# Shared-expert chunks spread over 14 iterations, a reciprocal root between two sets of scatters, an early table load and a reordered end

### What does this kernel compute?

```python
def layernorm(x): return (x - mean(x)) / sqrt(var(x) + 1e-5)
def geglu(x, w1, w2, w3): return gelu(x @ w1) * (x @ w2) @ w3      # 128 -> 512 -> 128

q = layernorm(x) @ Wq.T + bq;  k = ctx @ Wk.T;  v = ctx @ Wv.T + bv
x = x + softmax(q @ k.T / sqrt(128)) @ v @ Wo.T + bo
n = layernorm(x)
e = argmax(n @ Wg, axis=-1)                   # one of 8 experts for each token
x = x + geglu(n, w1s, w2s, w3s)               # shared expert: every token
x = x + geglu(n, W1[e], W2[e], W3[e])         # routed expert: the token's own
```

### Which lines change?

The 52 shared-expert chunks that ran four an iteration in iterations 2 to 14 run by a table `QUOTA`: four in iterations 2 to 11, three in 12 to 15. The 16 weight halves go two an iteration for four iterations and one for eight (`HALVES`). One group more is late (`LATE` = 4), and its `down` and `accumulate` move behind the loop. The lists of late groups are scattered two iterations after their attention, and the last `rstd2` stands ahead of the last set of scatters. An `Exp` of one column stands ahead of the exponentials. Behind the loop the tail's order is new: the pad addresses come right after the count, the first tile's weights are copied before the wait for the lists, and its parts are made before the last accumulation. At the end all inner products come before the output is read, in two reads, and the last stores go from two queues. `stage` moves in SBUF, so that `w12_t` no longer lies over it. The loops of the vector and tensor engines are changed as ScalarE's, from four fixed places to `chunks(i)`, with `down` and `accumulate` only for groups that aren't late.

```diff
...
-LATE = 3
+LATE = 4
...
+QUOTA = (0,) * 2 + (4,) * 10 + (3,) * 4
+HALVES = (2,) * 4 + (1,) * 8 + (0,) * 4
...
+
+
+def chunks(i):
+    first = sum(QUOTA[:i])
+    return range(first, first + QUOTA[i])
+
+
+def halves(i):
+    first = sum(HALVES[:i])
+    return range(first, first + HALVES[i])
...
-            stage = [eb(f"stage{i}", [P, G * ROW]) for i in range(STAGES)]
...
+            warm = eb("warm", [P, 1])
...
+            stage = [eb(f"stage{i}", [P, G * ROW]) for i in range(STAGES)]
...
-        tcmp = sg[1][0:1, 0:TILES * E].rearrange("p (c e) -> p c e", e=E)
-        tskip = sg[1][0:1, TILES * E:2 * TILES * E].rearrange("p (c e) -> p c e", e=E)
+        tcmp = xn[0][0:1, 0:TILES * E].rearrange("p (c e) -> p c e", e=E)
+        tskip = xn[1][0:1, 0:TILES * E].rearrange("p (c e) -> p c e", e=E)
...
-        y_at = 2 * F + RING * 2 * ROW
-        y_part = spent[:, y_at:y_at + LATE * G * D]
+        y_part = spent[:, 0:LATE * G * D]
...
             for i in range(NG):
                 if i + 2 < NG:
                     load_x(i + 2)
-                load_half(i)
-                if i + 2 < NG:
                     load_ctx(i + 2)
+                for n in halves(i):
+                    load_half(n)
...
             for r in range(RING):
                 sp.wait_ge(scattered[r], 32 * ((TILES - r + RING - 1) // RING))
-            late = slice((NG - LATE) * G, NG * G)
-            sp.dma_start(y_part.rearrange("p (b d) -> p b d", d=D), out_v[:, late, :]).then_inc(T.y_read, 16)
-            sp.wait_ge(T.y_based, 1)
-            done = slice((NG - LATE) * G, (NG - 1) * G)
-            sp.dma_start(out_v[:, done, :], y_part[:, 0:(LATE - 1) * G * D].rearrange("p (b d) -> p b d", d=D)
+            cut = (LATE - 1) * G * D
+            first, last = slice((NG - LATE) * G, (NG - 1) * G), slice((NG - 1) * G, NG * G)
+            sp.dma_start(y_part[:, cut:].rearrange("p (b d) -> p b d", d=D), out_v[:, last, :]).then_inc(T.y_read, 16)
+            sp.wait_ge(T.y_read, 16)
+            sp.dma_start(y_part[:, 0:cut].rearrange("p (b d) -> p b d", d=D), out_v[:, first, :]).then_inc(T.y_read, 16)
+            sp.wait_ge(T.y_based, 2)
+            sp.dma_start(out_v[:, first, :], y_part[:, 0:cut].rearrange("p (b d) -> p b d", d=D)
                          ).then_inc(T.y_stored, 16)
-            for j in range(G):
-                sp.wait_ge(T.last_out, j + 1)
-                at = ((LATE - 1) * G + j) * D
-                sp.dma_start(out_v[:, (NG - 1) * G + j, :], y_part[:, at:at + D]).then_inc(T.y_stored, 16)
-            sp.wait_ge(T.y_stored, (G + 1) * 16)
+
+            def store(j, n):
+                at = cut + j * D
+                sp.wait_ge(T.last_out, j + n)
+                sp.dma_start(out_v[:, (NG - 1) * G + j:(NG - 1) * G + j + n, :],
+                             y_part[:, at:at + n * D].rearrange("p (b d) -> p b d", d=D)).then_inc(T.y_stored, 16)
+
+            store(0, 2)
+            store(3, 1)
+            sp.wait_ge(T.y_stored, 4 * 16)
...
                     to_lists(i - 4)
                 if i >= 1:
                     rstd2(i - 1)
-                split(i)
+                if i >= 2 and is_late(i - 2):
+                    to_lists(i - 2)
+                for n in halves(i)[0:1]:
+                    split(n)
                 if i + 2 < NG:
                     rstd1(i + 2)
                     norm1(i + 2)
                 if i >= 1:
                     number_rows(i - 1)
-            to_lists(NG - 4)
+                for n in halves(i)[1:]:
+                    split(n)
+            to_lists(NG - 2)
             rstd2(NG - 1)
             number_rows(NG - 1)
-            to_lists(NG - 3)
-            to_lists(NG - 2)
             to_lists(NG - 1)
...
             for i in range(NG):
-                a, s = i - 1, i - 2
-                ffn = 0 <= s < NG - LATE
+                a = i - 1
                 evac_keys(i)
                 evac_x(i)
-                if ffn:
-                    gelu(NK * s)
-                    gelu(NK * s + 1)
+                for n in chunks(i)[0:2]:
+                    gelu(n)
                 evac_values(i)
-                if ffn:
-                    gelu(NK * s + 2)
+                for n in chunks(i)[2:3]:
+                    gelu(n)
+                nc.scalar.activation(warm[:, :], ones_f[:, :], ACT.Exp)
                 exponentials(i)
                 if a >= 0:
                     evac_hi(a)
                 evac_probs(i)
-                if ffn:
-                    gelu(NK * s + 3)
-
-            gelu(NK * (NG - 3))
-            gelu(NK * (NG - 3) + 1)
-            gelu(NK * (NG - 3) + 2)
+                for n in chunks(i)[3:]:
+                    gelu(n)
+
+            for n in range(NK * (NG - 3), NK * (NG - 2)):
+                gelu(n)
             evac_hi(NG - 1)
-            gelu(NK * (NG - 3) + 3)
-            for k in range(NK):
+            for k in range(2):
                 gelu(NK * (NG - 2) + k)
...
             act.wait_ge(T.tiles_ready, 1)
             act.wait_ge(T.half_split, NG)
+            act.wait_ge(T.att_ps, NG)
+            act.wait_ge(T.xy_read, NG)
+            e = load_expert(tile(0, 0))
+            for w in range(2):
+                copy_w12(tile(0, 0), w, e)
+            for k in range(2, NK):
+                gelu(NK * (NG - 2) + k)
             for r in range(STAGES):
                 act.wait_ge(listed[r], G * 16 * (NG // STAGES))
             act.wait_ge(T.inner_ready, NK * (NG - 1))
-            e = load_expert(tile(0, 0))
-            for w in range(2):
-                copy_w12(tile(0, 0), w, e)
             run_routed(act, slot)

             act.wait_ge(T.r_inner, 2 * TILES)
             for k in range(NK):
                 gelu(NK * (NG - 1) + k)
+            act.wait_ge(T.last_out, 3)
+            at = ((LATE - 1) * G + 2) * D
+            act.dma_start(out_v[:, (NG - 1) * G + 2, :], y_part[:, at:at + D]).then_inc(T.y_stored, 16)
...
-                if d >= 0:
+                if 0 <= d < NG - LATE:
                     accumulate(d)
-                if ffn:
-                    inner(NK * s + 3)
+                for n in chunks(i)[3:]:
+                    inner(n)

             end = NG - 1
+            inner(NK * (NG - 3))
             residual(end)
+            stats2(end)
             att_logits(end)
-            stats2(end)
             choose_best(end)
-            inner(NK * (NG - 3))
             choose(end)
             inner(NK * (NG - 3) + 1)
             norm2(end)
...
                 ins.then_inc(T.choice, 1)
                 dve.wait_ge(T.choice, links[0])

-            inner(NK * (NG - 3) + 2)
-            low(end)
             dve.wait_ge(T.counted, NG)
             ranks = bank[5][0:1, 0:E]
             link(nc.vector.tensor_copy(pad_i[:, :], ranks))
             dve.sem_inc(T.pads_ready, 1)
+            inner(NK * (NG - 3) + 2)
             link(nc.vector.tensor_tensor(cnt[:, :], ranks, start_e[0:1, :], ALU.subtract))
             link(nc.vector.tensor_scalar(cnt_i[:, :], cnt[:, :], float(R - 1), None, ALU.add))
             link(nc.vector.tensor_single_scalar(cnt_i[:, :], cnt_i[:, :], int(np.log2(R)), ALU.arith_shift_right))
             link(nc.vector.tensor_copy(cnt[:, :], cnt_i[:, :]))
+            accumulate(NG - 4)
             inner(NK * (NG - 3) + 3)
+            low(end)
             link(nc.vector.tensor_tensor_scan(tend[:, :], ones_f[0:1, :].to_broadcast([1, E]), cnt[:, :], 0.0,
                                               ALU.mult, ALU.add))
             link(nc.vector.tensor_scalar(spare[:, :], cnt[:, :], -1.0, float(PAD_TILES), ALU.mult, ALU.add))
-            inner(NK * (NG - 2))
-            accumulate(NG - 3)
             link(nc.vector.tensor_tensor(tcmp, iota_t[:, :].unsqueeze(2).to_broadcast([1, TILES, E]),
                                          tend[:, :].unsqueeze(1).to_broadcast([1, TILES, E]), ALU.is_ge))
+            inner(NK * (NG - 2))
             link(nc.vector.tensor_tensor(tskip, tcmp, spare[:, :].unsqueeze(1).to_broadcast([1, TILES, E]), ALU.mult))
-            inner(NK * (NG - 2) + 1)
             link(nc.vector.tensor_reduce(to_f[:, :], tskip, AX.X, ALU.add))
             link(nc.vector.tensor_tensor(to_f[:, :], to_f[:, :], iota_t[:, :], ALU.add))
             link(nc.vector.tensor_scalar(to[:, :], to_f[:, :], float(E * PAD_TILES), float(R), ALU.min, ALU.mult))
             link(nc.vector.tensor_reduce(te_f[:, :], tcmp, AX.X, ALU.add))
             link(nc.vector.tensor_scalar(te[:, :], te_f[:, :], float(E - 1), None, ALU.min))
             dve.sem_inc(T.tiles_ready, 1)
+            inner(NK * (NG - 2) + 1)
+            accumulate(NG - 3)
             inner(NK * (NG - 2) + 2)
             inner(NK * (NG - 2) + 3)
-            accumulate(NG - 2)

             def copy_w3(t):
                 e = dve.value_load(te[0:1, bass.ds(t.n, 1)], min_val=0, max_val=E - 1)
...

             dve.wait_ge(T.w3_loaded, 16)
             parts(tile(0, 0))
```

(69 more changed lines are left out.)

### What does the profiler show before the change?

How to read it: one execution, slowest core, us unless ns; L and a number is a source line. 1 busy time by engine, 2 the same in 40 slices (tenths; PEclk the granted TensorE clock), 3 DMA queues, 4 the chain that set the end, 5 groups by cost and what they waited for, 6 DMA issues and landing times.

```text
span 483.1 us, 10449 instructions
## 1 busy us (share of the span) xinstructions
PE 443.3 (92%) x3285; PEld 402.9 (83%) x3285; DVE 286.7 (59%) x798; ACT 263.0 (54%) x462; POOL 253.0 (52%) x392
## 2 busy tenths in 40 slices
PE   5577999999999999998776899999999999999985
PEld 5465888888888888887565899999999999999964
DVE  3565677766677666765534365656565656565533
ACT  2356655566655566654413276666666666666520
POOL 6854687767787767766472034444343434343430
PEclk9899999999999999997979599999999999999998
DMA  7221233312233212651157312222222322232013
GB/s 213 61 62 50 58 101 101 92 50 79 86 101 100 79 58 78 177 154 46 44 155 175 108 45 78 84 71 90 74 87 69 92 71 87 66 93 73 3 39 91
DMA packets 37032, 41.55 MB, mean 86 GB/s; under 512 B 4214, under 2 KB 30456, under 8 KB 36992
## 3 DMA queue, kind: packets, MB, share of 16 engines
q1 hardware_dynamic: 31136, 28.01, 20.6%
q0 software_dynamic: 5568, 12.63, 7.9%
q10 hardware_dynamic: 288, 0.42, 0.3%
HBM read 25.26 MB, written 16.69 MB: 87 GB/s over the span
## 4 chain that ended last, share of the span: by engine, by line
PE 79%; DVE 7%; issue 4%; DMA 4%; ACT 2%; SPq 2%; POOL 1%; POOLq 0%; DVEq 0%; ACTq 0%
PE bank L957 9%; PE bank L1060 8%; PE bank L1062 8%; PE bank L1061 8%; PE bank L1072 7%; PE xy L1072 7%; PE bank L946 4%; PE xy L892 4%; PE bank L948 4%; PE bank L947 4%; DVE res L590 3%; PE bank L901 3%; PE xy L921 3%; PE xy L881 2%; PE bank L909 1%
## 5 line engine op out<-in xcount | busy, mean ns | idle before, releaser
L438 POOL DMA_INDIRECT y<-row_buf,res x78 | 76.2, 978 | 133.9 <-DVE row_buf L811 128.4
L1060 PE MATMUL bank<-xh,w_t 128*128 128x256 f32 x312 | 95.6, 307 | 1.6 <-DVE xl L821 1.6
L410 POOL DMA_INDIRECT token_rows<-stage,pos x64 | 64.1, 1001 | 53.2 <-issue 52.9
L1062 PE MATMUL bank<-xh,w_t 128*128 128x256 f32 x312 | 89.0, 285 | 0.0
L1061 PE MATMUL bank<-xl,w_t 128*128 128x256 f32 x312 | 88.9, 285 | 0.0
L538 ACT CAST w_t<-w 128x1024 fp32r x78 | 81.3, 1044 | 13.1 <-issue 11.8
L804 DVE TENSOR_TENSOR sg<-sge,bank 128x512 f32<-128x512 f32 x78 | 53.4, 685 | 52.1 <-ACT sge L546 52.1
L546 ACT ACTIVATE sge<-bank 128x512 f32<-128x512 f32 x78 | 46.6, 597 | 64.6 <-PE bank L1062 61.4
L946 PE MATMUL bank<-parts_s,w 128*128 128x512 f32 x128 | 57.3, 447 | 10.9 <-DVE sg L680 7.4
L482 ACT ACTIVATE sge<-bank 128x512 f32<-128x512 f32 x64 | 38.5, 601 | 45.3 <-PE bank L948 44.0
L957 PE MATMUL bank<-w,sg 128*128 128x128 f32 x480 | 62.3, 287 | 0.8 <-DVE sg L680 0.8
(11 more groups left out here) (148 smaller groups left out, 772.7 us busy)
## 6 DMA issues: line engine op xcount, KB each, us to landing
res<-token_rows SPq DMA_DIRECT2D x39, 257.0 KB, 2.8
res<-x SPq DMA_DIRECT2D x16, 256.0 KB, 3.5
raw<-L_ffn_W SPq DMA_DIRECT2D x16, 256.0 KB, 3.7
cxT<-ctx_t SPq DMA_DIRECT2D x16, 154.0 KB, 2.8
token_rows<-padding SPq DMA_DIRECT2D x9, 257.0 KB, 5.2
y<-row_buf,res POOLq DMA_INDIRECT x78
token_rows<-stage,pos POOLq DMA_INDIRECT x64, 2.9
res<-y SPq DMA_DIRECT2D x1, 768.0 KB, 4.7
```

The lines of the kernel that those rows point to most:

```text
L410: nc.gpsimd.indirect_dma_start(rows, bass.IndirectOffsetOnAxis(ap=pos[g % 4][:, j:j + 1], axis=0), stage[g % STAGES][:, j * ROW:(j + 1) * ...
L438: nc.gpsimd.indirect_dma_start(out_rows, bass.IndirectOffsetOnAxis(ap=row_in[t.slot][:, j, 2 * D:ROW].bitcast(I32), axis=0), row_out[t.slo ...
L1060: mm(dst, hi, xh[q][:, :], start=True, stop=False)
L1062: last = mm(dst, lo, xh[q][:, :], start=False, stop=True)
```

### What were the times without the change?

| | |
|---|---|
| median of 3 runs | 487.72 us (484.08 to 487.96) |
| profiled execution | 485.06 us, span 483.1 us, mean granted clock 0.968 |
| PE busy | 443.3 us (92%) |
| DVE, ACT, POOL busy | 286.7, 263.0, 253.0 us |
| chain that ended last | PE 79%, DVE 7%, issue 4%, DMA 4% |

### Faster or slower?

Faster: a run takes 2.7% less time than it did.

The changed kernel takes 473.38 us (median of 4 runs, 472.35 to 474.91) against 487.21 us for the kernel before beside it: 13.8 us faster by the medians, whose quotient is 0.9716; the ratio taken over all these runs is 0.9731 (95% interval 0.9676 to 0.9785). The profiled execution took 472.35 us with a span of 470.4 us, 12.7 us under the span of before.

A forecast was written before the change was run, and what follows sets the result against it. The tensor engine was taken to pace attention wherever chunks are interleaved, and the routed stage to wait for the first list tile's chain through the last root and pads; 10 + 1 + 0.5 + 0.5 = 12 us gave 475.7 us, range 469.5 to 482.5.

The forecast's parts named there:

- The last attend 7 us earlier, by spreading the chunks: Attention stage, iterations 12 to 15: three lose a chunk, about 4.2 us; the last gains three, drops two down halves: about 7 us.
- The pad addresses 10 us earlier, mostly by the earlier attend: Chain to the first list tile: root behind earlier scatters, pad copy not behind the low part; about 10 us, mostly earlier attend.
- The pads and the first load keep their length: Between the pad addresses and the routed stage: the padding transfers and first load take as long as before, no gain.
- The first tile's parts first: 1 us: Start of the routed stage: making the first tile's parts before the accumulation gives about 1 us more.
- The end: 0.5 us: Kernel's end: the 4.54 us output-read wait no longer holds products, but serial reads and a larger store replace it; about 0.5 us.
- The first iterations: 1 us from the preloaded table, less some for two halves: First attention iterations: the preloaded table gives about 1 us, some lost to two weight halves each; 0.5 us in the sum.
- The way to not faster, GpSimd's two sets of scatters holding the roots: Iterations 14 and 15: held roots eat the 10 us, serial reads add 3: 489 us; chances 0.08 within 1%, 0.04 slower.

### Why the prediction held in its sum and missed in its terms

The forecast was 475.7 us, 12 us faster; 473.38 us was measured, 13.8 us faster. The main cause is the new order of the list scatters and of the work behind the last attend (the last group's product of probabilities and values). In the profiles, the first routed product comes 26.9 us behind the last attend instead of 38.1, 11.1 us of the 12.7 by which the span shrank. Three chains that had ended close together were shortened at once: the pad addresses (7.8 us behind the last attend instead of 14.0), the list scatters of the late groups (13.7 instead of 23.9) and the tensor engine's shared-expert work (24.8 instead of 31.0). Putting back a part takes much of it away: with the pad addresses behind the low part of the last group again, where the tensor engine's work is held too and then ends last, the first routed product comes at 32.0 us, with the lists in their old order at 32.8, and the ratio to the kernel before goes from 0.973 to 0.980 and 0.983. Doing one alone brings little: the kernel before with nothing but the last count and the pad copy moved has that copy 4.3 us earlier and the first tile's transpose 0.3 us earlier, since the last list scatter lands then. The 11 us are the upper end: in three other kernels with the same order behind the last attend (the spread of chunks undone, the weight halves later, a Gelu table loaded ahead) the first routed product came after 28.0, 29.5 and 30.3 us, so the new order is worth 8 to 11 us. The shortening of the tensor engine's work was not tested by itself.

Point by point:

- **The last attend 7 us earlier, by spreading the chunks.** This is the step that failed: it began at 232.84 us against 232.82. I took 1.4 us off each of three iterations that lose a chunk, 4.2 us, and a preloaded table, whose load takes 1.28 us, off the last; these make about 5.5 us, and the rest of the 7 had no term. But the last four distances from attend to attend, 14.62, 14.63, 14.04 and 12.58 us before, became 13.25, 14.38, 14.39 and 12.93, 0.92 us less in all: only the first of them fell by a chunk. What they gave was lost ahead of them, as the fifth attend and the twelfth came 0.94 us later. The fourth chunk's Gelu had loaded ScalarE's table at the end of an iteration, where ScalarE then sat idle for 2.26 us; without it the load of 1.28 us stood ahead of the next iteration's first chunk, and the tensor engine idled 0.59 us for it and 0.48 us, instead of 0.26, at the product that followed. With one column of Gelu computed where the fourth chunk's had been, the attends came 13.23 and 13.47 us apart. The Trainium skill, in "ScalarE: Activation LUTs", section "Table sets: the hidden batching unit", has exp and gelu as anchors of different table sets and asks to batch calls by set; the trace agrees, with two loads of 1.28 us in each iteration. The last distance grew for another reason: the probabilities were copied by 230.86 us, 0.85 us earlier than the 231.71 of before, but the change puts one chunk ahead of the last attend, and its six products ran from 230.13 to 232.84 us, 0.43 us apart from the second on where they are 0.23 us at the full clock. Undoing the spread alone moved the last attend, counted from the twelfth one, by 1.2 us.
- **The pad addresses 10 us earlier, mostly by the earlier attend.** They came 6.2 us earlier, all from the order: the last reciprocal root 1.85 us earlier, at 237.55 instead of 239.40, since the set of scatters ahead of it began at 232.70 and not at 234.47, and 4.4 us because the copy no longer waits for the low part. I had named both, without a price of their own.
- **The pads and the first load keep their length.** From the pad copy to the first load it was 14.3 us instead of 16.3, because the last padding landed in 3.66 us instead of 5.64. In three executions with the same order of pads it took 4.73, 4.98 and 5.62 us, so I don't count the 2 us as the change's; they are luck of the profiled execution.
- **The first tile's parts first: 1 us.** From the transpose to the first routed product it is 1.96 us instead of 4.95. The wait of 1.57 us for the parts is gone, which it is not in the kernel before with the pad copy moved; 1.2 us more come from the down half at the full clock. That the tensor engine would arrive there with an idle gap of 0.23 us and not of 2.14 was not in my sum, nor that the routed stage would be 1.5 us shorter, 191.65 us instead of 193.12. The Trainium skill, in "TensorE: Matmul & The Clock Gate", section "HAM oscillation — how this bites in real kernels", tells of a matmul kernel that falls to half rate each time it waits for transfers. The trace agrees: the granted clock from 260 to 275 us is 0.72 before and 1.00 after. Not every such wait did it, though: in the kernel before with the pad copy moved, the down half behind a wait of 1.86 us took 1.95 us.
- **The end: 0.5 us.** It was 0.1: 18.97 us instead of 19.1. The vector engine's wait for the output went from 4.54 to 3.24 us, and its last sum came 2.8 us earlier behind the last group's first chunk; but the stores behind that sum took 4.60 us to the end of the span instead of 1.96.
- **The first iterations: 1 us from the preloaded table, less some for two halves.** This can't be read: the second attend (the same product for the second group) began anywhere from 29.94 to 34.98 us in two executions of the same loop, and a kernel with one half in the first two iterations gained nothing (ratio 0.974 against 0.973).
- **The way to not faster, GpSimd's two sets of scatters holding the roots.** It did not come. The root of group 14 waited for its statistics and not for scatters. The last root did stand about 1.3 us behind the scatters of group 14. With the lists in their old order, which frees it, the pad addresses came 0.7 us earlier and the first tile 4 us later, because the lists then ended last.

So the sum was near by luck, for a reason other than the one given: the 7 us of earlier attend did not come, and the work behind the last attend, which I had priced at about 4 us, gave 11 in the profiled execution and 8 to 10 in the three kernels named above.

What stays open: whether the 3 us that a preloaded Gelu table gives the last attend, counted from the twelfth, reach the end. The ratio with it is 0.966 (0.961 to 0.971) against 0.973 (0.968 to 0.979), and in the profiled execution the gain was gone by the first routed product.

### What carries over to other kernels?

Where one stage waits for several chains of the stage before, list them with the time at which each ends, and price a change by the second-latest chain: one chain shortened alone by 4.3 us moved the first tile by 0.3 us here, all three together moved the first routed product by 8 to 11. When a periodic piece of work is taken out of an iteration, look for what it did on the side, such as a table load in an idle slot. Put the short work that starts a long transfer ahead of any wait for another engine: the copy of 8 pad addresses takes 0.15 us and had stood 4 us behind a low part that it doesn't need.

### What did the runs show of the hardware?

The first 35 us of this program are not steady in time: two executions of the same loop reached the second attend at 29.94 and 34.98 us, with granted clocks of 0.83 and 0.50 from 20 to 30 us; 0.50 is the lower level of 1.2 GHz all through. A list scatter lands 2.9 to 3.1 us after its issue on the median of the loop (60 to 230 us) in all eight traces. From 240 to 262 us, where the padding transfers of 257 KB run beside the scatters, the median is 4.6 to 6.4 us in seven of them, and the last of a row took 6.52 and 6.77 us. In the eighth, with the pad addresses behind the low part, the first padding is issued at 248.6 us, behind the last of the four scatters at 247.4, and their median is 2.7 us.
